# Graph kernel with four layers: which nodes the dense chain takes and which the link groups take

**Profiler page.** The page is one execution under the profiler, slowest core; times in us unless marked ns, Lnnn a source line. Parts: engine busy times, 40 slices in busy tenths (PEclk is TensorE's granted clock), DMA queues, the critical chain, the costliest instruction groups (busy, mean ns, idle before and its releaser), DMA issues. The chain is left out here.

```text
span 6136.9 us, 94789 instructions
## 1 busy us (share of the span) xinstructions
PE 5167.8 (84%) x23690; PEld 3888.2 (63%) x23690; DVE 4560.9 (74%) x13038; ACT 3817.9 (62%) x11901; POOL 3041.7 (50%) x2581
## 2 busy tenths in 40 slices
PE   2788899999999988888888998988899989945654
PEld 1566666666677776767666666667777767733443
DVE  7676655555677787887787888878878777768886
ACT  0587765666899766666655555565555567755555
POOL 1677777422444455555355665543333230057776
PEclk7899999999999999999988888889999989955555
DMA  1577543343566554545344444434544431134442
GB/s 49 183 266 255 193 136 113 125 142 112 195 221 220 184 183 165 190 171 183 137 141 155 157 154 159 161 109 141 166 153 152 137 109 54 39 115 138 139 138 94
DMA packets 362734, 925.74 MB, mean 151 GB/s; under 512 B 66872, under 2 KB 140715, under 8 KB 362198
## 3 DMA queue, kind: packets, MB, share of 16 engines
q1 hardware_dynamic: 271078, 702.73, 33.4%
q0 software_dynamic: 91120, 216.96, 12.1%
HBM read 568.39 MB, written 361.72 MB: 152 GB/s over the span
## 5 line engine op out<-in xcount | busy, mean ns | idle before, releaser
L2207 POOL DMA_INDIRECT got<-hop,end_i x600 | 642.6, 1071 | 725.0 <-PE psum L1014 466.0
L2207 POOL DMA_INDIRECT got<-tab,end_i x600 | 702.8, 1171 | 441.7 <-PE psum L1122 266.7
L1122 PE MATMUL psum<-got,sf 128*128 128x264 f32 (+2 forms) x1200 | 470.4, 482 | 365.0 <-DVE got L1946 288.4
L1014 PE MATMUL psum<-got,sf 128*128 128x256 f32 x1600 | 507.1, 399 | 104.8 <-ACT got L1278 96.8
L1122 PEld LDWEIGHTS psum<-got,sf 128*128 128x128 f32 x1200 | 238.8, 240 | 470.6 <-DVE got L1946 350.4
L1014 PEld LDWEIGHTS psum<-got,sf 128*128 128x128 f32 x1600 | 289.5, 195 | 269.4 <-issue 99.8
L2298 POOL DMA_INDIRECT out<-res,out_i x200 | 211.4, 1057 | 463.9 <-DMA out<-hd 358.0
L963 PE MATMUL psum<-h_t,w 128*128 128x512 f32 x784 | 380.3, 616 | 68.5 <-DVE h_t L1705 68.5
L1162 ACT ACTIVATE squares<-res,l_sv 128x256 f32<-128x256 f32 x600 | 297.3, 496 | 223.7 <-DVE l_sv L1851 188.7
L1278 ACT COPY got<-psum 1x256 f32<-1x256 f32 x796 | 280.0, 352 | 239.2 <-PE psum L1014 184.2
L1316 ACT ACTIVATE res<-res,l_mo 128x256 f32<-128x256 f32 x600 | 310.8, 589 | 147.7 <-DVE l_mo L1839 147.5
(11 more groups left out here) (438 smaller groups left out, 14914.2 us busy)
## 6 DMA issues: line engine op xcount, KB each, us to landing
own<-hop SPq DMA_DIRECT2D x150, 512.0 KB
x_t<-res SPq DMA_DIRECT2D x150, 512.0 KB
xo<-x_t SPq DMA_DIRECT2D x150, 512.0 KB, 3.7
hop<-res SPq DMA_DIRECT2D x100, 512.0 KB
x_in<-in_x SPq DMA_DIRECT2D x98, 512.0 KB, 4.6
out<-hd SPq DMA_DIRECT2D x98, 512.0 KB
tab<-tab SPq DMA_DIRECT2D x50, 536.0 KB, 2.7
own<-tab SPq DMA_DIRECT2D x50, 536.0 KB
```

The lines of the kernel that those rows point to most:

```text
L1014: T.matmul(o, sf_of(q)[:, k * P:(k + 1) * P], got_of(q)[:, k * FEAT:(k + 1) * FEAT], start=(p < 3), stop=True).then_inc(at("l_agg"), 1)
L1122: T.matmul(bank(3 + k % 2)[:, 0:g.ext], sf_[:, k * P:(k + 1) * P], got_of(q)[:, k * g.width:k * g.width + g.ext], start=True, stop=True).t ...
L2207: eng.indirect_dma_start(out=dst, out_offset=None, in_=table, in_offset=bass.IndirectOffsetOnAxis(ap=idx, axis=0), bounds_check=rows_ - 1, ...
```

**Timings so far.**

| | us |
|---|---|
| time, median of 3 runs (6144.05 to 6154.5) | 6154.19 |
| span of the profiled execution | 6136.9 |
| PE busy | 5167.8 (84%) |
| DVE busy | 4560.9 (74%) |
| ACT busy | 3817.9 (62%) |
| POOL busy | 3041.7 (50%) |
| first gather of the first pass | 196.3 |
| first gather from a hop table (second pass) | 794.6 |
| first gather from an attention table (fifth pass) | 3036.1 |
| last gather of the last pass | 6055.6 |

**Computes.**

```python
x = _layernorm(x + _L0_gnn_ref(x, edge_index, W1, b1, W2, b2, a))      # two hypergraph convolutions, PReLU
x = _layernorm(x + _L1_gnn_ref(x, src, dst, W_s, b_s, W_r, b_r, a_w, a_b))   # GATv2, 8 heads
x = _layernorm(x + _L2_gnn_ref(x, edge_index, W, att_src, att_dst, bias, Wp, bp))  # GAT, 4 heads, projection
x = _layernorm(x + _L3_gnn_ref(x, edge_index, W, att_src, att_dst, bias))    # GAT, 4 heads, relu, row norm
```

**Modification.** The dense chain takes only nodes that no link group writes. A destination's slots other than its last one now host one unlinked node each: they gather that node's row as their own, select themselves, write its output row. The nodes left over are 50000 - 126 x 200 = 24,800, 49 dense groups. Their numbers are a list made at the start, so dense rows are gathered and scattered by index on GpSimd. A third list (unlinked nodes) is packed beside the lists of links and loops, an expansion step deals nodes to the slots, and a second selection matrix, made from the hosts' node numbers, is stored beside the first. The last pass no longer waits for the dense stores. The core of the diff:

```diff
@@ dense_parts @@
     for d in range(nd):
-        if d >= 2:
-            add(("Y", "xin", d), 0.4, [("T", "x0", d - 2), ("T", "x1", d - 2)], landing=4.0)
+        add(("G", "xin", d), 5.2, [spots, ("T", "x0", d - 2), ("T", "x1", d - 2)], landing=2.5)
...
-        add(("Y", "dst", d), 0.35, [("S", "ln", d)] + ([("Y", "dst", d - 1)] if d == nd - 1 else []), landing=3.0)
+        add(("G", "dst", d), 5.2, [("S", "ln", d)], landing=2.5)
@@ schedule @@
-    for k in range(bits):
-        add(("V", "pack", k), 4.7, [("V", "pack", k - 1) if k else ("V", "prep", 0)], **first)
-    add(("V", "place", 0), 4.8, [("V", "pack", bits - 1)], **first)
...
+    for name, turn, place, cut in (("links", 2.9, 1.9, 1.5), ("free", 2.9, 0.8, 1.2), ("loops", 2.9, 0.9, 1.2)):
+        order = dict(rank=rank)
+        for k in range(bits):
+            add(("V", f"pack {name}", k), turn, [("V", f"pack {name}", k - 1) if k else before], **order)
+        add(("V", f"place {name}", 0), place, [("V", f"pack {name}", bits - 1)], **order)
...
+    add(("V", "prep", 0), 36.0, [("V", "cut free", bits - 1), ("V", "owncols", 0)], rank=-4.5)
...
+    add(("V", "expand", 0), 6.5, [("G", "block", 0), ("V", "rowsc", 0)], rank=-5.5)
...
-                put(("V", "sel", q), 0.68, here("Yrec") + gone(b, {0: [("Y", "s8st"), ("S", "sel")]}))
+                put(("V", "sel", q), 1.37, here("Yrec") + [("V", "owncols", 0)] + gone(b, {0: [("Y", "s8st"), ("S", "sel")]}))
...
-                put(("S", "selm", q), 1.45 if p == HOPS else 0.8, here("Ssel") + (early("T", "spr") if j >= 2 else [("V", "es", q - i - 1)]))
+                put(("S", "selm", q), 0.61, here("Ssel") + (early("T", "spr") if j >= 2 else [("V", "es", q - i - 1)]))
...
-                over = [("Y", "dst", d) for d in range(max(0, nd - 3), nd)] if i == 0 else [("G", "out", q - 1)]
-                put(("G", "out", q), 5.2, here("Snorm") + over, landing=2.5)
+                put(("G", "out", q), 5.2, here("Snorm"), landing=2.5)
@@ build_program @@
-    nd = -(-n // ROWS)
     ng = -(-links // (LINKS * K))
     nt = ng * K
+    half = 2
+    lanes = nt // half
+    nd = -(-(n - (LINKS - 1) * nt) // ROWS)
@@ scalar, selm @@
-                to_sm, sel = (v.rearrange("p (k m) -> p k m", k=K) for v in (sm[:, par, :], sf_of(q)))
-                if p == HOPS:
-                    for k in range(K):
-                        S.mul(to_sm[:, k, 1:P], sel[:, k, 1:P], lastc[:, k, i:i + 1])
-                else:
-                    S.copy(to_sm[:, :, 1:P], sel[:, :, 1:P])
-                S.copy(to_sm[:, :, 0], col0[:, :, i]).then_inc(at("l_sm"), 1)
+                S.copy(sm[:, par, :], s8_of(q)[:, ROWS:2 * ROWS]).then_inc(at("l_sm"), 1)
@@ vector, sel @@
-                V.tensor_tensor(s8_of(q).rearrange("p (k m) -> p k m", k=K), rec_a[:, small["rec"].slot(q), :].rearrange("p (k m) -> p k m", k=K),
-                                dstc[:, :, i].unsqueeze(2).to_broadcast([P, K, P]), ALU.is_equal).then_inc(at("l_s8m"), 1)
+                for s, column in enumerate((dstc, ownc)):
+                    m = V.tensor_tensor(s8_of(q)[:, s * ROWS:(s + 1) * ROWS].rearrange("p (k m) -> p k m", k=K),
+                                        rec_a[:, small["rec"].slot(q), s * ROWS:(s + 1) * ROWS].rearrange("p (k m) -> p k m", k=K),
+                                        column[:, :, i].unsqueeze(2).to_broadcast([P, K, P]), ALU.is_equal)
+                m.then_inc(at("l_s8m"), 1)
@@ gpsimd @@
+        def gpsimd_dense(eng, name, d):
+            if name == "xin":
+                if d >= 2:
+                    eng.wait_ge(at("t_fill"), max(fill_no["x0", d - 2], fill_no["x1", d - 2]) + 1)
+                else:
+                    eng.wait_ge(at("d_idx"), 1)
+                for k in range(K):
+                    gather(eng, a["x"], x_in[:, d % 2, k, :], didx[:, K * d + k:K * d + k + 1], n, at(f"d_xin{d % 2}"))
+            else:
+                eng.wait_ge(at("d_ln"), d + 1)
+                for k in range(K):
+                    eng.indirect_dma_start(out=out, out_offset=bass.IndirectOffsetOnAxis(ap=didx[:, K * d + k:K * d + k + 1], axis=0),
+                                           in_=hd[:, d % 3, k, :], in_offset=None, bounds_check=n - 1,
+                                           oob_is_err=False).then_inc(at(f"d_st{d % 3}"), 16)
...
             elif name == "out":
                 eng.wait_ge(at("l_ln"), ln_of(q) + 1)
-                if i == 0:
-
-                    for d in range(max(0, nd - 3), nd):
-                        eng.wait_ge(at(f"d_st{d % 3}"), 16 * (d // 3 + 1))
```

More of the change, by code:

```diff
@@ L227, in schedule @@
[L227 to L234, removed]
@@ new lines, in schedule @@
+    add(("T", "prep", 0), 6.0, [("T", "turnd", 0)], rank=-4.5)
+    before, rank = ("V", "spots", 0), -9.0
+    for name, turn, place, cut in (("links", 2.9, 1.9, 1.5), ("free", 2.9, 0.8, 1.2), ("loops", 2.9, 0.9, 1.2)):
[3 more added lines that the diff above has]
+        add(("V", f"place {name}", 0), place, [("V", f"pack {name}", bits - 1)], **order)
+        for i in range(bits):
+            if i:
+                add(("V", f"cut {name}", i), 0.6 + cut * 2 ** (bits - 1 - i) / 512, [("V", f"cut {name}", i - 1) if i > 1 else ("V", f"place {name}", 0)], **order)
+            add(("G", f"emit {name}", i), 1.3, [("V", f"cut {name}", i) if i else ("V", f"place {name}", 0)], landing=2.5, **order)
+        before, rank = ("V", f"place {name}", 0), rank + 4.0
@@ new lines, in sent @@
+    def sent(name):
+        return [("G", f"emit {name}", i) for i in range(bits)]
+    add(("V", "prep", 0), 36.0, [("V", "cut free", bits - 1), ("V", "owncols", 0)], rank=-4.5)
+    add(("Y", "didx", 0), 0.5, sent("free"), landing=4.0, **first)
+    add(("V", "didx", 0), 0.4, [("Y", "didx", 0)], rank=-6.0)
+    early = dict(rank=-6.5)
+    add(("Y", "links", 0), 0.5, sent("links"), landing=4.0, **early)
+    add(("V", "rowsa", 0), 3.6, [("Y", "links", 0)], **early)
+    add(("T", "turna", 0), 0.4, [("V", "rowsa", 0)], **early)
@@ L257, in schedule @@
     for p in range(7):
-        start = [("V", "rows3", 0), ("G", "rows3", 0), ("Y", "rows3", 0)]
+        start = [("G", "init", 0), ("V", "cols", 0)]
         if p == 1:
@@ L638, in build_program @@
+            count_f = tb("count_f", [P, 3])
+            count_x = tb("count_x", [P, 3], I32)
+            part_x = tb("part_x", [P, 3, 2, bits], I32)
+            part_f = tb("part_f", [P, 3, 2, bits])
             lane_f = tb("lane_f", [P, 1])
             size_f = tb("size_f", [P, bits])
[L640 to L643, removed]
@@ L653, in build_program @@
-            pad_rec = tb("pad_rec", [1, (loop_off - links), 2])
[L654 to L662, removed]
+            dump_f = tb("dump_f", [P, 3, bits])
@@ L723, in build_program @@
                        "bq0", "bq1", "sq20", "sq21", "sq3", "hd0", "hd1", "rl0", "rl1", "sqn", "ud", "squ", "ln", "xin", "dst"}
+        xin_v = {d: 16 * K * (d // 2 + 1) for d in range(nd)}
+        dst_v = {d: 16 * K * (d // 3 + 1) for d in range(nd)}
         n_w = 21 + P // cols1
@@ L1578, in vector_edges, with slot_of @@
             vector_edges.count = count[0]
         vector_edges.count = 0
-        def slot_of(eng, done, link, m, lanes, out_):
-            c, r, x, y = (qf[0:lanes, s, 0:m] for s in range(4))
-            ci, ki = qi[0:lanes, 0, 0:m], qi[0:lanes, 1, 0:m]
+        def slot_of(eng, done, link, m, count, out_):
+            c, r, x, y = (qf[0:count, s, 0:m] for s in range(4))
+            ci, ki = qi[0:count, 0, 0:m], qi[0:count, 1, 0:m]
             done(V.tensor_scalar(x, link, 1.0 / LINKS, None, ALU.mult))
@@ L2192, in gpsimd_rows @@
-        def gpsimd_rows(eng):
-            eng.wait_ge(at("r_rows"), 1)
-            eng.memset(tail_r[:], FAR).then_inc(at("r_tz"), 1)
-            eng.wait_ge(at("r_tz"), 1)
-            for k in range(K):
-                gather(eng, ctab[0:n, :], tail_r[:, k:k + 1], tail_x[:, k:k + 1], n, at("r_tail"))
-            eng.wait_ge(at("r_done"), 1)
+            t, table = {"links": (0, recs), "free": (1, ftab), "loops": (2, ctab)}[name]
+            if name == "free" and i == 0:
+                eng.wait_ge(at("r_pad"), 48)
@@ new lines, in gpsimd_tails, with gpsimd_init @@
+        def gpsimd_tails(eng):
+            eng.wait_ge(at("r_rows"), 2)
+            eng.wait_ge(at("e_sent_loops"), 16 * bits)
+            eng.wait_ge(at("e_pad"), 4)
+            for s in range(half):
+                gather(eng, ctab[0:n, :], tail_r[:, s:s + 1], tail_x[:, s:s + 1], n, at("r_tail"))
+        def gpsimd_init(eng):
+            eng.wait_ge(at("w_ready"), 1)
+            eng.wait_ge(at("r_rows"), 1)
+            eng.wait_ge(at("e_sent_links"), 16 * bits)
+            eng.wait_ge(at("e_sent_free"), 16 * bits)
+            eng.wait_ge(at("r_pad"), 48)
@@ L2305, in gpsimd_program @@
                     gpsimd_prep(eng)
-                elif part[0] == "emit":
-                    gpsimd_emit(eng, part[1])
```

(14 more changed lines are left out.)

571 lines of the change are left out of this document (330 added, 241 removed).

**Effect.** Run time went down by 7.2%.

The changed kernel takes 5705.26 us (median of 4 runs, 5699.69 to 5712.53) against 6150.06 us for the kernel before (4 runs): ratio 0.9283, 95% interval 0.9269 to 0.9296. The profiled span is 5697.3 us against 6136.9.

The account below looks back on a forecast made before the run. The kernel was taken to end in two hardly overlapping blocks: dense work (TensorE 92% busy), then the last link pass (DVE 82% busy). Terms: 6154 - 430 - 80 + 30 + 50 = about 5720 us, range 5520 to 5890.

Parts of the forecast that it names:

- Tail block: Between 4930 and 5402 us, almost pure dense work before the last pass's scatter: it goes, less some 40 us, about 430 us.
- Gap filling in passes 4 to 6: 29 dense groups in gaps from 2060 to 4930 us mostly go; 640 us of TensorE, counted as only 80 us gained.
- Indirect dense transfers: Eight a dense group on GpSimd, 390 us, in the busy first pass; push dense work into later passes, cost 30 us.
- Start: Before the passes: packing a third list, the expansion step and a doubled selection compare lengthen it by about 50 us.
- The rival: Clock at 0.51 from 3036 us on lengthens link groups' TensorE work, adds some 600 us, near 6300 us; slower: chance 0.03.

**Why the prediction was right, and where its reasons were not.**

The forecast was 5720 us in 5520 to 5890, faster; 5705 us was measured. The sum of its terms (-430) lies near the 445 us measured, but only its largest term held in size, and that one for a reason that was partly wrong. That the sum came so close is luck: the fill of passes 4 to 6 was off by 118 us one way, a gain of 76 us in the second pass that the sum does not name went the other, and so did two costs, 50 and 20 us too high.

**The main cause.** The change cuts the dense chain from 98 groups to 49, and a group's price depends on the pass in which it lies. In the kernel before, 20 groups lay in the last pass, which took 1207 us and takes 791 without them: 416 of the 440 us of profiled gain. Another 9 left the second pass (764 to 688 us). Cutting the old kernel to 49 groups and changing nothing else gave 5597 us, 553 less, with a last pass of 816 us; so fewer dense groups alone explain more than the whole gain, and some 25 of the 416 us come from other parts of the change.

**Tail block, -430 us forecast, 416 measured.** The size was right. The mechanism named was that the link groups of the last pass stand still behind the dense stores, as GpSimd's idle 358 us suggested. Taking away only that wait, with all 98 groups, brought 63 us; the forecast lumped the wait with the work behind it, and the halving took both away. A wait that is named by the profile is worth what the waiting work could have used: here each group cost 15 to 19 us whether it was mixed with the link groups or ran in a block. DVE was 79% busy in the pass alone and 82% with dense groups mixed in. That DVE's busy time sets the price fits these rows in part; it was not tested by changing DVE's work, and extra work on TensorE alone (326 us of needless matmuls) lengthened the pass by 55 us.

**Gap filling in passes 4 to 6, -80 us forecast, +38 measured** (1012, 1061, 833 us became 1046, 1051, 847). The step that failed is that these 29 groups would mostly go: 28 are still there. The forecast did say that indirect transfers push dense work into later passes, but it did not follow that through to the gaps. The chain starts at 1170 us, does nothing in the first pass, where the old kernel placed 19 groups, and fills passes 3 to 6 with 46 groups where 47 lay before. The 49 groups that vanished are 19 of the first pass, 9 of about 8 us, 1 of the fifth pass and 20 of about 20 us. In the changed kernel 17 dense groups in the first pass cost 21 us, so the 19 were nearly free. The size was wrong as well: in the old kernel cut to 49 groups, where all 29 do go, passes 4 to 6 are 159 us shorter.

**Indirect dense transfers, +30 us forecast.** "They push dense work into later passes rather than set the pace" was right; the first pass grew by 10 us only. What the late start costs over the whole kernel is small: with plain transfers for the dense rows the chain started at once and the fourth pass fell from 1046 to 906 us, but the total moved by 10 us only, since the second pass took 12 groups for 3 (758 us for 688), the first grew by 21 us, and the fifth, left empty, took 1107 us for 1051. That fifth pass is also the largest part of what still separates this version (5695 us) from the old kernel cut to 49 groups (5597 us): 1107 against 1036 us, both without dense groups. In the version with 2 dense groups the same pass fell from 1111 to 1031 us by one planned length of the schedule, so a poorer order is the likely cause; in the version with plain transfers it was not tested. The Trainium skill, "DMA: Bandwidth & Descriptors", section "Issuing engine by pattern", gives indirect transfers to GpSimd. The kernel does so, all 196 dense loads by list stand on POOL at a median of 999 ns; no run here tries another engine.

**Start, +50 us forecast, 0 measured.** The first gather starts at 196.5 us, 196.3 before. The timeline shows what moved: the links and the unlinked nodes are packed ahead of the first gather, but the loops' list was put behind it (its scatters run from 202 to 214 us, before from 123 to 147), and so was the fix-up's gather from it (from 792 us, before from 171). The preparation of weights stood ahead of the packing (32 to 68 us on DVE) and now follows it (151 to 187), still ahead of the first gather. No run takes these apart.

**The rival, a clock of 0.51 from the fifth pass on and 6300 us.** The clock stayed at 0.87 and 0.93 in passes 5 and 6, where dense groups stayed. Its premise failed too: where they were taken away the clock fell only to 0.74 to 0.81 in the fifth pass and 0.79 in the sixth, and the sixth did not get longer (833 us with nine groups, 832 to 836 with none). A direct test kept the order and left out the dense products of the last 16 groups: the clock fell to 0.80, passes 5 and 6 got some 45 us longer and the kernel 30, with less work. So the mechanism exists, at less than a tenth of the feared 600 us. The Trainium skill, "TensorE: Matmul & The Clock Gate", section "What's actually happening", says that the throttled state is the default and activity releases it. The trace agrees in kind, 0.50 in the third pass without dense groups and 0.99 with 18 of them. But needless matmuls did not pay: in the fifth pass they lifted the clock from 0.74 to 0.81 and cost 115 us, in the last from 0.53 to 0.75 and cost 55.

**What to carry to other kernels.**

Filler work has a price for each stage, and a count of its groups by stage beside the stage lengths shows it. Here a dense group cost about 1 us in the first pass, which waits for GpSimd, and in the sixth; 3 in the fifth, 6 in the third, 8 to 10 in the second, 11 to 13 in the fourth and 15 to 20 in the last, where DVE was some 80% busy. TensorE's busy share alone would not have told this: without dense groups it was 78% in the fourth pass (697 of 890 us) and 82% in the sixth (687 of 835). Before a wait is blamed, ask what the waiting engine's neighbours would have done without it; taking away only the wait is the cheap test. Moving filler can pay as cutting it does, if there is room where it goes: with 7 dense groups more, but 16 of them in the first pass and none in the fourth, the kernel took 5603 us instead of 5705. Merely holding groups out of the fourth pass pushed 10 of them into the last and took 5771.

**What was not expected.**

A list schedule is not steady: one planned length (0.61 us for 1.45, and for 0.8 in the two passes behind) moved a pass of 50 groups from 1031 to 1111 us with the same instructions, and made no difference once dense groups lay in the gaps (5603 and 5607 us). Comparing a stage between two kernels whose schedules were computed anew can carry an error of this size, some 7%, which is more than the effect of the clock that was looked for.

TensorE at the lower level (1.2 GHz, granted 0.50) did not hurt where something else set the pace: the first pass took 609 us at 0.50 without dense work and 599 at 0.95 with 19 groups, the latter in the kernel before.
